# Routing and first tile of a mixture of experts: turned pairs, parted rows and first weights moved ahead

## Chip, cores and metric

The kernel runs on one core of a Trainium2 chip. The metric is the device time of one execution in microseconds (us). TensorE is called PE here (PEld is its weight load), VectorE DVE, ScalarE ACT, GpSimd POOL; SP is SyncE, which issues most transfers.

## The reference

The program runs two layers of a Perceiver on `x` (8 sequences of 64 rows, 512 wide): cross attention, self attention and a feed-forward part each. The change touches the feed-forward part of the first layer, a mixture of experts with low rank additions. For every normalised row `x`:

```
logits = x @ gate_w.T                     # 8 experts
top, where = two largest logits           # a pair of weights and a pair of experts
gates: softmax of the chosen logits along the sequence axis of 64 rows
for each of the two chosen experts e:
    u = x @ w_up.T   + 2 * (x @ up_A[e].T)   @ up_B[e].T      # 1408 hidden
    g = x @ w_gate.T + 2 * (x @ gate_A[e].T) @ gate_B[e].T
    h = silu(u) * g
    out += gate * (h @ w_down.T + 2 * (h @ down_A[e].T) @ down_B[e].T)
```

All arithmetic is in 32 bits. The kernel keeps large products close to that by parting each operand into a high part in fp32r and a low part, the remainder, and by adding three products of the parts.

## The kernel before

The 512 rows are four tiles of 128, the width of 512 is four chunks of 128, and the hidden width of 1408 is eleven tiles of 128. `expert_ffn` runs two stages, each a block of its own that ends with all engines meeting. `ffn_routing` is the first, `ffn_hidden` the second. Each engine has its own list of instructions in a block, in the order written, and engines wait for each other's semaphores only.

Routing. SP fetches the gate weights, a table, the low rank `A` matrices (`fr_an`) and, last, four pieces of `down_B` (`fr_bdn`). PE transposes all of these (L1706, L1710, L1714), then the normalised rows (L186), which ACT copies to `c.xT` (L199). PE computes the logits (L1721) and then, over all low ranks of all experts at once, the two low rank products, one for `up` and one for `gate` (L1727, four matmuls each). Meanwhile DVE finds the two largest logits and their places (`pair`). PE transposes these pairs (L1731), DVE copies them to `pairT` (L1775) and works out the gates with one Exp on ACT, and PE spreads experts and gates over 128 partitions (L1742: 16 small products, four to each of four results, the two of the expert numbers first). DVE makes the two masks `mk` from the experts (L1788), multiplies the low rank products by them (L1792 and L1793), subtracts (L1796), and copies the gates to `cb` (L1799).

Hidden. Weights come in two buffers by parity of the hidden tile: `wn` (rows of `w_up` and `w_gate`), `bn`, `adn`, `wdn`. SP issues the first two tiles' loads (six transfers each, L1905 to L1912) at the start of the block and then one tile whenever a buffer falls free. ACT copies the high part of `c.xT` (four chunks, L1996) and of four low rank inputs (`fh_in00` to `fh_in11`, L1999), DVE makes the low parts (`split`, L111). PE clears two accumulating banks with a product by zeros (L1937), and waits for all eight splits:

```python
for s in range(2):
    pe.matmul(LOW[s], zeros[:, :], a0[0][:, :], start=True, stop=True)
pe.wait_ge(x_done, DC + 4)
```

Then all engines follow the same written plan of steps, `plan`: a prologue, a loop over pairs of hidden tiles, and a last part. Capital letters are PE's, small ones those of ACT and DVE: `W` transposes weights and `w` parts them, `L`/`l` does the same for the low rank weights, `D`/`d` for the down projection, `U` and `G` are the two products (twelve matmuls for the rows, at L116 to L118, and three for each low rank input), `A` is the low rank part of the down projection. The prologue begins `W0 w0 W1 w1 L l U0 G0 W0 W1 w0 w1 U1 G1`. Silu is ACT's (L2017), the products with it are DVE's (L2070, L2072).

Of the kernel before, what the change touches and what calls it, by code (L numbers as in the profile page):

```python
# [14 lines left out]
F32 = mybir.dt.float32  # L15
F32R = mybir.dt.float32r
# [7 lines left out]
P = 128  # L24
# [84 lines left out]
def split(v, hi, lo, exact):  # L109

    return v.tensor_tensor(lo, exact, hi.bitcast(F32), ALU.subtract)  # L111
# [1530 lines left out]


def expert_ffn(nc, c, d):


    with Stage(nc, "ff") as st:
        ps = st.psum()
        cb = [st.sb(f"cb{s}", [P, B * S]) for s in range(2)]
        mk = [st.sb(f"mk{s}", [P, B * S]) for s in range(2)]  # L1650
        a0 = [st.sb(f"a0{k}", [P, B * S]) for k in range(2)]
        ad = [st.sb(f"ad{k}", [P, B * S]) for k in range(2)]
        bdT = st.sb("bdT", [P, D])
        ffn_routing(nc, c, d, ps, cb, mk, a0, ad, bdT)
        ffn_hidden(nc, c, d, ps, cb, mk, a0, ad, bdT)


def ffn_routing(nc, c, d, ps, cb, mk, a0, ad, bdT):
    with Stage(nc, "fr") as st:
# [26 lines left out]
        with nc.Block() as block:  # L1686
            @block.sync
            def _(sp):
                for dst, src in ((gw[:, :], d["L0_ffn_gate_w"]), (pick[:, :, :], c.tables["pick"]), (expert[:, :], c.tables["expert"]),
                                 (an[0][:, :], d["L0_ffn_up_A"].rearrange("e r d -> (e r) d")),  # L1690
                                 (an[1][:, :], d["L0_ffn_gate_A"].rearrange("e r d -> (e r) d"))):
                    sp.dma_start(dst, src).then_inc(loaded, 16)
                for t in range(DC):
                    sp.dma_start(bdn[:, t, :].rearrange("p (e r) -> p e r", e=E),
                                 d["L0_ffn_down_B"][:, t * P:(t + 1) * P, :].rearrange("e p r -> p e r")
                                 ).then_inc(loaded_b, 16)

            @block.gpsimd
# [4 lines left out]
            def _(pe):  # L1703
# [20 lines left out]
                pe.wait_ge(aT_done, 2)  # L1724
                for k in range(2):
                    for j in range(DC):
                        mm = pe.matmul(ps[:, 3 + k, :], aT[k][:, j, :], c.xT[:, j, :], start=(j == 0), stop=(j == DC - 1))  # L1727
                    mm.then_inc(a_ready, 1)
                pe.wait_ge(pairs_ready, 2)
                for k in range(2):  # L1730
                    mm = pe.transpose(ps[0:8, 7, k * P:(k + 1) * P], pair[:, k, :, :].rearrange("p t s -> p (t s)"),  # L1731
                                      c.ident[:, :])
                mm.then_inc(pairs_flipped, 1)

                pe.wait_ge(gates_ready, 1)
# [11 lines left out]
            def _(act):  # L1747
# [8 lines left out]
                act.activation(bdT[:, :], ps[:, 5, :], ACT.Copy).then_inc(bd_flipped, 1)  # L1756
                ln.scalar(act)
                act.wait_ge(exp_in, 1)
                act.activation(pairT[:, 0, :], pairT[:, 0, :], ACT.Exp).then_inc(exp_out, 1)

            @block.vector
            def _(v):
                ln.vector(v)
                v.wait_ge(logits_ready, 1)
                vec(v, v.tensor_copy(logits[:, :, :].rearrange("p t e -> p (t e)"), ps[:, 6, 0:T * E]))
# [35 lines left out]

def ffn_hidden(nc, c, d, ps, cb, mk, a0, ad, bdT):

# [4 lines left out]
    with Stage(nc, "fh") as st:  # L1808
        split_pair = lambda name, shape: [st.sb(f"{name}{i}", shape, F32R) for i in ("hi", "lo")]
        wn = [[st.sb(f"wn{u}{k}", [P, D]) for k in range(2)] for u in range(2)]  # L1810
        bn = [[st.sb(f"bn{u}{k}", [P, P]) for k in range(2)] for u in range(2)]
        adn = [st.sb(f"adn{u}", [P, P]) for u in range(2)]
        wdn = [st.sb(f"wdn{u}", [P, DC, P]) for u in range(2)]
        wT = [[split_pair(f"wT{u}{k}", [P, D]) for k in range(2)] for u in range(2)]
        bT = [split_pair(f"bT{u}", [P, 2 * P]) for u in range(2)]
        adT = [st.sb(f"adT{u}", [P, P]) for u in range(2)]
        wdT = split_pair("wdT", [P, HT, D])
        xT = split_pair("xT", [P, DC, B * S])
        low_in = [[split_pair(f"in{s}{k}", [P, B * S]) for k in range(2)] for s in range(2)]
# [5 lines left out]
        low = [st.sb(f"low{s}", [P, B * S]) for s in range(2)]  # L1825
        zeros = st.sb("zeros", [P, P])
        loaded = [st.sem(f"loaded{u}") for u in range(2)]
        loaded_d = [st.sem(f"loaded_d{u}") for u in range(2)]
        x_hi, x_done = st.sem("x_hi"), st.sem("x_done")
        w_hi, w_done = st.sem("w_hi"), st.sem("w_done")  # L1830
# [68 lines left out]
        with nc.Block() as block:  # L1899
            @block.sync  # L1900
            def _(sp):
                def load(u, m):
                    rows = bass.ds(m * P, P)
                    for k, w in enumerate((d["L0_ffn_w_up"], d["L0_ffn_w_gate"])):
                        sp.dma_start(wn[u][k][:, :], w[rows, :]).then_inc(loaded[u], 16)  # L1905
                    sp.dma_start(adn[u][:, :], d["L0_ffn_down_A"][:, :, rows].rearrange("e r h -> (e r) h")).then_inc(loaded[u], 16)
                    for k, w in enumerate((d["L0_ffn_up_B"], d["L0_ffn_gate_B"])):
                        sp.dma_start(bn[u][k][:, :].rearrange("p (e r) -> p e r", e=E),
                                     w[:, rows, :].rearrange("e p r -> p e r")).then_inc(loaded[u], 16)

                def load_down(u, m):
                    sp.dma_start(wdn[u][:, :, :], d["L0_ffn_w_down"][:, bass.ds(m * P, P)].rearrange("(t p) h -> p t h", p=P)  # L1912
                                 ).then_inc(loaded_d[u], 16)

                def reload(u, m):

                    sp.wait_ge(w_done, 3 * m - 3)
                    sp.sem_inc(apart, 1)
                    load(u, m)
                    sp.wait_ge(wd_done, m - 1)  # L1920
                    sp.sem_inc(apart, 1)
                    load_down(u, m)

                for u in range(2):
                    load(u, u)
                    load_down(u, u)
                with sp.Fori(0, STEPS) as i:
                    for u in range(2):
                        reload(u, 2 * i + (u + 2))
                reload(0, HT - 1)  # L1930

            @block.tensor
            def _(pe):

                pe.wait_ge(zeroed, 1)
                for s in range(2):
                    pe.matmul(LOW[s], zeros[:, :], a0[0][:, :], start=True, stop=True)  # L1937
                pe.wait_ge(x_done, DC + 4)

                def body(part, i, first):  # L1940
                    for off, op, k in plan(part):
# [15 lines left out]
                        if op in "UG":  # L1957
# [9 lines left out]
                            if k == 0 and m == 0:  # L1967
                                pe.wait_ge(w_done, 3 * h + 3)

                            matmul3(pe, bank, [a[:, m * P:(m + 1) * P] for a in bT[u]], [a[:, :] for a in low_in[k][m]],  # L1970
                                    start=False, stop=True, skip_group_check=True).then_inc(ready, 1)
# [20 lines left out]
            def _(act):  # L1992
                for sem in (silu_done, silu_done):
                    act.sem_inc(sem, 1)
                for j in range(DC):
                    act.activation(xT[0][:, j, :], c.xT[:, j, :], ACT.Copy).then_inc(x_hi, 1)  # L1996
                for s, ins in enumerate((a0, ad)):
                    for k in range(2):
                        act.activation(low_in[s][k][0][:, :], ins[k][:, :], ACT.Copy).then_inc(x_hi, 1)  # L1999

                def body(part, i, first):
                    for off, op, k in plan(part):
# [5 lines left out]
                        if op == "l":  # L2008
                            act.activation(adT[u][:, :], src[:, 2 * P:3 * P], ACT.Copy).then_inc(w_hi, 1)
                            act.activation(bT[u][0][:, :], src[:, 0:2 * P], ACT.Copy).then_inc(w_hi, 1)  # L2010
                        if op == "d":
                            act.activation(wdT[0][:, bass.ds(h, 1), :].rearrange("p a n -> p (a n)"), src, ACT.Copy
                                           ).then_inc(wd_hi, 1)
# [24 lines left out]
            def _(v):  # L2038
                for sem in (*free.values(), prod_done, prod_done):
                    v.sem_inc(sem, 1)  # L2040
                v.memset(zeros[:, :], 0.0).then_inc(zeroed, 1)
                parts = [(c.xT[:, j, :], [a[:, j, :] for a in xT]) for j in range(DC)] + [
                    (ins[k][:, :], [a[:, :] for a in low_in[s][k]]) for s, ins in enumerate((a0, ad)) for k in range(2)]
                for n, (exact, (hi, lo)) in enumerate(parts):
                    v.wait_ge(x_hi, n + 1)
                    split(v, hi, lo, exact).then_inc(x_done, 1)
                v.wait_ge(x_done, DC + 4)

                def body(part, i, first):
                    for off, op, k in plan(part):  # L2050
                        u, h = (off + 1) % 2, first + off
                        if op in "wld":
# [12 lines left out]
                            wait_copied(v, part, i, (off, op.upper(), k))  # L2065
                            v.sem_inc(wd_done if op == "d" else w_done, 1)
                        if op == "G":
                            v.wait_ge(silu_done, 2 * h + k + 3)
# [1390 lines left out]
```

## Time and profile before

| | |
|---|---|
| median of 3 runs | 2455.55 us (2453.12 to 2455.9) |
| profiled execution | 2456.55 us |
| its span, first to last instruction | 2454.6 us |
| routing stage | about 1061 to 1098 us of the span |
| hidden stage | about 1098 to 1247 us of the span |
| mean granted clock of PE | 0.957 of full speed |

Times in the rows are microseconds from the start of the span; a busy time is that of recorded instructions. A wait is put down to the engine and line that ended it.

### The profile page before, as it was taken

What the parts mean: (1) busy time and instruction counts of PE and PEld (TensorE: products, weight loads), DVE (VectorE), ACT (ScalarE), POOL (GpSimd) and SP (SyncE); (2) the same over time, 40 slices, a digit from 0 to 9 for tenths busy, and PEclk for the clock granted to TensorE, in tenths of its full rate; (3) what the DMA queues carried; (4) which work ended last, traced back from release to release, by engine and by line L of the source; (5) the groups of instructions that cost most, each with busy time, mean ns of one, the idle gap of its engine ahead of it and who ended that gap; (6) DMA issues with size and microseconds to landing.
All of it is one profiled execution on the core that took longest, in us unless ns stands there. A gap on an engine that the chain in (4) does not pass through costs nothing. (4 is left out here: it accounts for less than half of the span.)

```text
span 2454.6 us, 47417 instructions
## 1 busy us (share of the span) xinstructions
PE 2226.3 (91%) x16908; PEld 1760.0 (72%) x16908; DVE 1585.9 (65%) x2656; ACT 1181.0 (48%) x2263; POOL 1028.8 (42%) x708
## 2 busy tenths in 40 slices
PE   4699999999997999969989999999999998788866
PEld 2677777777774888847767788888888876666644
DVE  5358887788787333344432788888888884666563
ACT  2355656565653333313213676666667662333251
POOL 5159888888885000001110455455455560111320
PEclk8699999999998999979999999999999999899889
DMA  3000000001001222113221000000000001211200
GB/s 116 2 26 28 29 28 2 29 28 50 2 2 36 65 68 68 39 34 89 69 93 38 27 28 17 13 28 21 17 20 28 1 1 69 67 44 43 83 1 18
DMA packets 106426, 89.89 MB, mean 37 GB/s; under 512 B 33104, under 2 KB 86624, under 8 KB 106224
## 3 DMA queue, kind: packets, MB, share of 16 engines
q1 hardware_dynamic: 105936, 87.21, 11.7%
q8 instruction: 124, 2.03, 0.3%
q14 instruction: 78, 0.64, 0.1%
q0 software_dynamic: 288, 0.00, 0.0%
HBM read 86.15 MB, written 1.05 MB: 36 GB/s over the span
## 5 line engine op out<-in xcount | busy, mean ns | idle before, releaser
L2437 POOL TENSOR_TENSOR xT<-xT,x1b_ring 128x512 f32<-128x512 f32 (+1 forms) x176 | 248.1, 1410 | 212.1 <-ACT x1b_ring L2567 205.4
L1082 POOL TENSOR_TENSOR x0b_krstd<-x0b_krstd,minus_half 128x24 f32<-128x24 f32 x64 | 266.8, 4169 | 87.2 <-DVE x0b_krstd L1149 82.0
L1102 POOL TENSOR_TENSOR xT<-xT,x0b_ring 128x512 f32<-128x512 f32 (+1 forms) x167 | 233.5, 1398 | 31.4 <-ACT x0b_ring L1337 15.6
L111 DVE TENSOR_TENSOR x1b_plo<-x1b_ring,x1b_phi 128x512 fp32r<-128x512 f32 (+1 forms) x208 | 222.6, 1070 | 5.7 <-issue 4.8
L1337 ACT ACTIVATE x0b_ring<-x0b_ring 128x512 f32<-128x512 f32 (+1 forms) x208 | 131.0, 631 | 168.2 <-DVE x0b_ring L1167 160.7
L2582 ACT ACTIVATE x1b_ring<-x_ps,x1b_keymask 128x512 f32<-128x512 f32 (+1 forms) x208 | 142.9, 687 | 130.4 <-DVE xT L2509 125.6
L1180 DVE TENSOR_TENSOR x0b_ring<-x_ps,x0b_krstd 128x512 f32<-128x512 f32 (+1 forms) x208 | 142.6, 686 | 58.5 <-PE x_ps L942 56.5
L116 PE MATMUL x_ps<-x1b_qy,x1b_yT 128*128 128x512 f32 (+1 forms) x416 | 175.3, 421 | 4.7 <-ACT x1b_ring L2582 3.2
L2509 DVE SCALAR_TENSOR_TENSOR xT<-x_ps,x1b_keymask,xT 128x512 f32<-128x512 f32 (+1 forms) x176 | 131.3, 746 | 57.7 <-PE x_ps L118 56.5
L116 PE MATMUL x_ps<-x1b_phi,x1b_yv 128*128 128x512 f32 (+1 forms) x416 | 166.0, 399 | 1.5 <-ACT x1b_out_sb L2549 1.5
L118 PE MATMUL x_ps<-x1b_qy,x1b_yT 128*128 128x512 f32 (+1 forms) x416 | 163.9, 394 | 0.0
L117 PE MATMUL x_ps<-x1b_qy,x1b_yT 128*128 128x512 f32 (+1 forms) x416 | 163.8, 394 | 0.0
L118 PE MATMUL x_ps<-x1b_phi,x1b_yv 128*128 128x512 f32 (+1 forms) x416 | 163.4, 393 | 0.0
L117 PE MATMUL x_ps<-x1b_plo,x1b_yv 128*128 128x512 f32 (+1 forms) x416 | 162.5, 391 | 0.0
L2567 ACT ACTIVATE x1b_ring<-x1b_ring 128x512 f32<-128x512 f32 (+1 forms) x208 | 131.0, 630 | 63.9 <-DVE x1b_ring L2478 63.1
L1167 DVE TENSOR_TENSOR x0b_ring<-x0b_ring,x_ps 128x512 f32<-128x512 f32 (+1 forms) x208 | 140.9, 681 | 15.3 <-PE x_ps L958 4.1
L942 PE MATMUL x_ps<-x0b_qbd,x0b_kT 64*128 64x128 f32 x1664 | 150.0, 298 | 0.9 <-DVE x0b_ring L1180 0.5
L1190 DVE TENSOR_TENSOR xT<-xT,x0b_ring 128x512 f32<-128x512 f32 (+1 forms) x176 | 142.8, 811 | 6.1
L111 POOL TENSOR_TENSOR x1b_yv<-x_y,x1b_yv 128x256 fp32r<-128x256 f32 (+1 forms) x104 | 87.8, 844 | 131.5 <-ACT x1b_yv L2596 130.2
L2478 DVE TENSOR_TENSOR x1b_ring<-x1b_ring,x_ps 128x512 f32<-128x512 f32 (+1 forms) x208 | 140.8, 677 | 1.7 <-PE x_ps L2347 1.7
L2560 ACT ACTIVATE x1b_phi<-x1b_ring 128x512 fp32r<-128x512 f32 (+1 forms) x208 | 130.3, 626 | 6.9 <-PE x_ps L118 5.8
L942 PEld LDWEIGHTS x_ps<-x0b_qbd,x0b_kT 64*128 64x128 f32 x1664 | 110.0, 187 | 24.8 <-issue 6.5
(605 smaller groups left out, 5660.6 us busy)
## 6 DMA issues: line engine op xcount, KB each, us to landing
x_y<-in_ctx_dram SPq DMA_DIRECT2D x8, 1536.0 KB
x_y<-in_ctx_dram SPq DMA_DIRECT2D x24, 512.0 KB, 3.8
a_wn<-in_L_attn_W_Q_dram SPq DMA_DIRECT2D x16, 256.0 KB, 3.2
a_wn<-in_L_attn_W_K_dram SPq DMA_DIRECT2D x16, 256.0 KB, 3.6
a_wn<-in_L_attn_W_V_dram SPq DMA_DIRECT2D x16, 256.0 KB, 4.0
a_won<-in_L_attn_W_O_dram SPq DMA_DIRECT2D x16, 256.0 KB, 2.9
x1a_wq<-in_L_xattn_Wq_dram SPq DMA_DIRECT2D x8, 512.0 KB, 9.3
x1c_wo<-in_L_xattn_Wo_dram SPq DMA_DIRECT2D x8, 512.0 KB, 8.2
```

Source lines behind the costliest of these rows:

```text
L111: return v.tensor_tensor(lo, exact, hi.bitcast(F32), ALU.subtract)
L116: pe.matmul(out, lhs[0], rhs[0], start=start, stop=False, **kw)
L117: pe.matmul(out, lhs[0], rhs[1], start=False, stop=False, **kw)
L118: return pe.matmul(out, lhs[1], rhs[0], start=False, stop=stop, **kw)
L942: return pe.matmul(ps[:, S_BANKS[(TILES * seq + n) % len(S_BANKS)], i * P:(i + 1) * P], kT[rows, g, kt * P:(kt + 1) * P], qbd[rows, 2 * ha ...
L1082: ins = g_.tensor_tensor(r, r, c.minus_half[:, 0:8].unsqueeze(1).broadcast_to([P, whole, 8]), ALU.pow)
L1102: g_.tensor_tensor(total[half][0:m, :], old, src, ALU.add).then_inc(summed, 1)
L1167: v.tensor_tensor(slot, slot, ps[0:m, M_BANK, :], ALU.subtract).then_inc(shifted, 1)
L1180: v.tensor_tensor(slot.rearrange("p (h s) -> p h s", s=S), ps[0:m, S_BANKS[(TILES * seq + n) % len(S_BANKS)], :].rearrange("p (h s) -> p h ...
L1190: v.tensor_tensor(run[half][0:m, :], before, slot, ALU.max).then_inc(max_done, 1)
L2437: g_.tensor_tensor(total[half][0:m, :], old, src, ALU.add).then_inc(summed, 1)
L2582: act.activation(ring[0:m, key_slot(par, n, LIFE), :], ps[0:m, S_BANK + n % 2, :], ACT.Identity, bias=keymask[0:m, kt:kt + 1]).then_inc(ke ...
```

## The change

Five edits, all in these two stages. (1) In PE's list of routing, the transposes of the pairs move between the first low rank product and the second. (2) The parting of the normalised rows (`xT`, four copies on ACT and four splits on DVE) moves from the start of the hidden stage into routing, after the rows are transposed. (3) The twelve loads of the first two tiles' weights move from the start of the hidden stage to the end of SP's list in routing; their buffers and semaphores are held by a new class, `FirstWeights`, and live through both stages. (4) The zero products take `zeros` in fp32r and a chunk of the parted rows in place of `a0`. (5) The wait for all eight splits goes. The four low rank inputs are parted on ACT and DVE after the first `l` step, and PE waits for each part right before the low rank product that reads it.

```diff
+class FirstWeights:
+    def load(self, sp, u, m):
...
+    def load_down(self, sp, u, m):
...
 def ffn_routing(...):
...
+                for u in range(2):
+                    first.load(sp, u, u)
+                    first.load_down(sp, u, u)
...
                 pe.wait_ge(aT_done, 2)
-                for k in range(2):
+
+                def low_rank(k):
                     for j in range(DC):
                         mm = pe.matmul(ps[:, 3 + k, :], aT[k][:, j, :], c.xT[:, j, :], start=(j == 0), stop=(j == DC - 1))
                     mm.then_inc(a_ready, 1)
+                low_rank(0)
                 pe.wait_ge(pairs_ready, 2)
                 for k in range(2):
                     mm = pe.transpose(ps[0:8, 7, k * P:(k + 1) * P], pair[:, k, :, :].rearrange("p t s -> p (t s)"),
                                       c.ident[:, :])
                 mm.then_inc(pairs_flipped, 1)
+                low_rank(1)
...
                 ln.scalar(act)
+                act.wait_ge(ln.xT_done, T)
+                for j in range(DC):
+                    act.activation(first.xT[0][:, j, :], c.xT[:, j, :], ACT.Copy).then_inc(first.x_hi, 1)
...
                 ln.vector(v)
+                for j in range(DC):
+                    v.wait_ge(first.x_hi, j + 1)
+                    split(v, first.xT[0][:, j, :], first.xT[1][:, j, :], c.xT[:, j, :]).then_inc(first.x_done, 1)
...
 def ffn_hidden(...):
-        zeros = st.sb("zeros", [P, P])
+        zeros = st.sb("zeros", [P, P], F32R)
...
-                for u in range(2):
-                    load(u, u)
-                    load_down(u, u)
...
-                    pe.matmul(LOW[s], zeros[:, :], a0[0][:, :], start=True, stop=True)
-                pe.wait_ge(x_done, DC + 4)
+                    pe.matmul(LOW[s], zeros[:, :], xT[0][:, 0, :], start=True, stop=True)
...
+                            if part == "prologue":
+                                pe.wait_ge(x_done, DC + 2 * k + m + 1)
                             matmul3(pe, bank, [a[:, m * P:(m + 1) * P] for a in bT[u]], [a[:, :] for a in low_in[k][m]],
...
+                            if part == "prologue" and h == 0:
+                                high_inputs()          # ACT, in step "l"
...
+                            if part == "prologue" and op == "l" and h == 0:
+                                low_inputs()           # DVE, in step "l"
```

## Rows read from the trace of the kernel before

**Rows 1.** The page: PE's busy time, share of the span and instructions.
```profile
PE 2226.3 (91%) x16908; PEld 1760.0 (72%) x16908; DVE 1585.9 (65%) x2656; ACT 1181.0 (48%) x2263; POOL 1028.8 (42%) x708
```

**Rows 2.** Windows: stretch and length, busy time by engine, PE's clock, DMA share, GB/s.
```profile
1108.60:1206.00 97.40, 97.34 (x463) 76.62 (x463) 46.18 (x72) 27.90 (x58) 15.21 (x16) 1.00 0.37 87
```

**Rows 3.** Timeline of routing: start, length, engine, line, operation, idle time before and releaser.
```profile
1079.61 9.67 PE L1727 MATMUL ff_ps<-xT,fr_aT 128*128 128x512 f32 x16
...
1081.19 0.17 DVE L1773 CAST fr_pair<-fr_where 128x8 f32<-128x8 uint32 x1
...
1085.25 0.19 PEld L1727 LDWEIGHTS ff_ps<-xT,fr_aT 128*128 128x128 f32 x1 [0.24 <-issue]
...
1089.12 0.38 PE L1731 MATMUL ff_ps<-ident,fr_pair 128*8 128x128 f32 x2
...
1089.53 0.41 DVE L1775 COPY fr_pairT<-ff_ps 8x256 f32<-8x256 f32 x1 [8.18 <-PE ff_ps L1731]
...
1090.00 3.83 PE L1742 MATMUL ff_ps<-fr_pairT,fr_pick 8*128 8x128 f32 x32 [0.51 <-DVE fr_pairT L1775]
...
1091.65 1.39 DVE L1788 TENSOR_SCALAR ff_mk<-ff_ps,fr_expert 128x512 f32<-128x512 f32 x2
...
1097.40 0.68 DVE L1799 COPY ff_cb<-ff_ps 128x512 f32<-128x512 f32 x1
```

**Rows 4.** Timeline of the start of the hidden stage.
```profile
1098.51 2.19 ACT L1996 ACTIVATE fh_xThi<-xT 128x512 fp32r<-128x512 f32 x4 [7.60 <-PEq L1686]
...
1099.17 2.50 DVE L111 TENSOR_TENSOR fh_xTlo<-xT,fh_xThi 128x512 fp32r<-128x512 f32 x4
...
1099.24 3.78 PE L1937 MATMUL ff_ps<-ff_a,fh_zeros 128*128 128x512 f32 x4 [5.41 <-DVE fh_zeros L2041]
...
1102.16 0.61 ACT L1999 ACTIVATE fh_in11hi<-ff_ad 128x512 fp32r<-128x512 f32 x1
...
1104.22 1.94 PE L1955 MATMUL ff_ps<-ident,fh_wn 128*128 128x128 f32 x8 [1.20 <-DVE fh_in11lo L111]
...
1106.98 0.76 PE L116 MATMUL ff_ps<-fh_xThi,fh_wT00hi 128*128 128x512 f32 x1 [0.17 <-DVEq L2066]
...
1107.41 1.28 ACT L2017 ACT_TABLE_LOAD   x1
...
1107.91 0.42 DVE L111 TENSOR_TENSOR fh_bT0lo<-ff_ps,fh_bT0hi 128x256 fp32r<-128x256 f32 x1 [0.22 <-DVE fh_wT01lo L111]
1107.97 0.63 PE L118 MATMUL ff_ps<-fh_xThi,fh_wT00lo 128*128 128x512 f32 x1
...
1110.59 0.39 PE L116 MATMUL ff_ps<-fh_in00hi,fh_bT0hi 128*128 128x512 f32 x1
...
1111.47 0.60 ACT L2017 ACTIVATE xn<-ff_ps 128x512 f32<-128x512 f32 x1 [2.77 <-PE ff_ps L118]
...
1114.95 0.69 DVE L2070 TENSOR_TENSOR xn<-xn,ff_ps 128x512 f32<-128x512 f32 x1 [6.62 <-PE ff_ps L118]
```

**Rows 5.** Waits in routing: total, times, longest.
```profile
ACT fr_pairT L1759 <- DVE fr_pairT L1780: 17.1, 1, 17.1
DVE fr_logits L1765 <- PE ff_ps L1721: 12.9, 1, 12.9
```

**Rows 6.** Windows of both stages, for PE's clock (third number from the end).
```profile
1084.80:1094.80 10.00, 8.53 (x45) 5.53 (x43) 4.72 (x11) 0.31 (x1) 0.00 (x0) 1.00 0.00 0
...
1095.00:1108.40 13.40, 7.78 (x19) 4.55 (x20) 9.91 (x17) 7.01 (x13) 0.00 (x0) 0.50 0.63 147
```

**Rows 7.** Transfers: timeline of the last of routing, windows with the DMA share.
```profile
1063.41 3.06 SPq L1694 DMA_DIRECT2D fr_bdn<-in_L_ffn_down_B_dram  x4
...
1068.91 1.12 PE L1714 MATMUL ff_ps<-ident,fr_bdn 128*128 128x128 f32 x4 [0.15 <-DMA fr_bdn<-in_L_ffn_down_B_dram]
...
1068.00:1069.00 1.00, 0.84 (x5) 0.45 (x4) 0.00 (x0) 0.74 (x2) 0.00 (x0) 0.50 0.00 0
...
1099.00:1107.50 8.50, 6.88 (x16) 3.89 (x17) 6.25 (x11) 5.62 (x13) 0.00 (x0) 0.50 0.92 208
```

More of the change, by code:

```diff
@@ L1641, with __init__ @@
 ALPHA = 2.0
+class FirstWeights:
+    def __init__(self, st, d):
+        self.d = d
+        self.wn = [[st.sb(f"wn{u}{k}", [P, D]) for k in range(2)] for u in range(2)]
+        self.bn = [[st.sb(f"bn{u}{k}", [P, P]) for k in range(2)] for u in range(2)]
+        self.adn = [st.sb(f"adn{u}", [P, P]) for u in range(2)]
+        self.wdn = [st.sb(f"wdn{u}", [P, DC, P]) for u in range(2)]
+        self.xT = [st.sb(f"xT{i}", [P, DC, B * S], F32R) for i in ("hi", "lo")]
+        self.loaded = [st.sem(f"loaded{u}") for u in range(2)]
+        self.loaded_d = [st.sem(f"loaded_d{u}") for u in range(2)]
+        self.x_hi, self.x_done = st.sem("x_hi"), st.sem("x_done")
+    def load(self, sp, u, m):
+        d, rows = self.d, bass.ds(m * P, P)
+        for k, w in enumerate((d["L0_ffn_w_up"], d["L0_ffn_w_gate"])):
+            sp.dma_start(self.wn[u][k][:, :], w[rows, :]).then_inc(self.loaded[u], 16)
+        sp.dma_start(self.adn[u][:, :], d["L0_ffn_down_A"][:, :, rows].rearrange("e r h -> (e r) h")
+                     ).then_inc(self.loaded[u], 16)
+        for k, w in enumerate((d["L0_ffn_up_B"], d["L0_ffn_gate_B"])):
+            sp.dma_start(self.bn[u][k][:, :].rearrange("p (e r) -> p e r", e=E),
+                         w[:, rows, :].rearrange("e p r -> p e r")).then_inc(self.loaded[u], 16)
+    def load_down(self, sp, u, m):
+        sp.dma_start(self.wdn[u][:, :, :], self.d["L0_ffn_w_down"][:, bass.ds(m * P, P)].rearrange("(t p) h -> p t h", p=P)
+                     ).then_inc(self.loaded_d[u], 16)
 def expert_ffn(nc, c, d):
@@ L1653, in expert_ffn, with ffn_routing @@
         bdT = st.sb("bdT", [P, D])
-        ffn_routing(nc, c, d, ps, cb, mk, a0, ad, bdT)
-        ffn_hidden(nc, c, d, ps, cb, mk, a0, ad, bdT)
-def ffn_routing(nc, c, d, ps, cb, mk, a0, ad, bdT):
+        first = FirstWeights(st, d)
+        ffn_routing(nc, c, d, ps, cb, mk, a0, ad, bdT, first)
+        ffn_hidden(nc, c, d, ps, cb, mk, a0, ad, bdT, first)
+def ffn_routing(nc, c, d, ps, cb, mk, a0, ad, bdT, first):
     with Stage(nc, "fr") as st:
@@ L1799, in _, with ffn_hidden @@
                     v.tensor_copy(cb[s][:, :], ps[:, s, :])
-def ffn_hidden(nc, c, d, ps, cb, mk, a0, ad, bdT):
+def ffn_hidden(nc, c, d, ps, cb, mk, a0, ad, bdT, first_weights):
     with Stage(nc, "fh") as st:
         split_pair = lambda name, shape: [st.sb(f"{name}{i}", shape, F32R) for i in ("hi", "lo")]
[L1810 to L1813, printed above, removed]
+        wn, bn, adn, wdn = first_weights.wn, first_weights.bn, first_weights.adn, first_weights.wdn
+        xT, x_hi, x_done = first_weights.xT, first_weights.x_hi, first_weights.x_done
+        loaded, loaded_d = first_weights.loaded, first_weights.loaded_d
         wT = [[split_pair(f"wT{u}{k}", [P, D]) for k in range(2)] for u in range(2)]
@@ L1817, in ffn_hidden @@
         wdT = split_pair("wdT", [P, HT, D])
-        xT = split_pair("xT", [P, DC, B * S])
         low_in = [[split_pair(f"in{s}{k}", [P, B * S]) for k in range(2)] for s in range(2)]
@@ L1825, in ffn_hidden @@
         low = [st.sb(f"low{s}", [P, B * S]) for s in range(2)]
-        zeros = st.sb("zeros", [P, P])
-        loaded = [st.sem(f"loaded{u}") for u in range(2)]
-        loaded_d = [st.sem(f"loaded_d{u}") for u in range(2)]
-        x_hi, x_done = st.sem("x_hi"), st.sem("x_done")
+        zeros = st.sb("zeros", [P, P], F32R)
         w_hi, w_done = st.sem("w_hi"), st.sem("w_done")
@@ L1901, in _ @@
             def _(sp):
[L1902 to L1913, printed above, removed]
                 def reload(u, m):
@@ L1918, in reload @@
                     sp.sem_inc(apart, 1)
-                    load(u, m)
+                    first_weights.load(sp, u, m)
                     sp.wait_ge(wd_done, m - 1)
                     sp.sem_inc(apart, 1)
-                    load_down(u, m)
-                for u in range(2):
-                    load(u, u)
-                    load_down(u, u)
+                    first_weights.load_down(sp, u, m)
                 with sp.Fori(0, STEPS) as i:
@@ L1994, in _, with high_inputs @@
                     act.sem_inc(sem, 1)
[L1995 to L1999, printed above, removed]
+                def high_inputs():
+                    for s, ins in enumerate((a0, ad)):
+                        for k in range(2):
+                            act.activation(low_in[s][k][0][:, :], ins[k][:, :], ACT.Copy).then_inc(x_hi, 1)
                 def body(part, i, first):
@@ L2040, in _, with low_inputs @@
                     v.sem_inc(sem, 1)
[L2041 to L2047, printed above, removed]
+                v.memset(zeros[:, :].bitcast(F32), 0.0).then_inc(zeroed, 1)
+                def low_inputs():
+                    for s, ins in enumerate((a0, ad)):
+                        for k in range(2):
+                            v.wait_ge(x_hi, DC + 2 * s + k + 1)
+                            split(v, low_in[s][k][0][:, :], low_in[s][k][1][:, :], ins[k][:, :]).then_inc(x_done, 1)
                 def body(part, i, first):
```

## Prediction

> **What bounds the kernel now.** I read the page first: TensorE (PE) is busy nine tenths of the span [rows 1], so time can only be won where PE waits or does avoidable work. The diff touches one layer, the mixture of experts, and in it the routing stage and the first microseconds of the hidden stage. The stretches of the hidden stage come next: from 1108.6 to 1206 us PE is busy 97.34 of 97.40 us at full clock [rows 2]. The reader is to see that the loop over the hidden tiles leaves no hole, so that a start moved by x moves the layer's end by x; the next layer begins behind a barrier. All gain or loss must therefore come from the chain before 1107 us. The timeline of the routing stage [rows 3] shows that chain: low rank products on PE (L1727), pairs turned (L1731), a copy on VectorE (DVE, L1775), spreading products on PE (L1742), then DVE alone from 1091.65 to 1098.08 us. The timeline of the hidden stage's start [rows 4] goes on: PE begins at 1099.24 with the zero products (L1937, 3.78 us), stands still 1.20 us until the last split of inputs (`fh_in11lo`), and takes its first weights (L1955) at 1104.22. Waits [rows 5], granted clock [rows 6] and transfers [rows 7] say what else is near this chain.
>
> **Pairs turned between the products.** Before, 16 records of low rank products (two for each of the 8) precede the transposes. The eighth begins at 1085.25 us; from there to 1089.12 are nine records, 0.43 us each [rows 3]. So the first product of four ends at 1085.68. The pairs are ready at 1081.36, long before, so PE need not wait for them. The two transposes hold PE at most 0.38 us, of which I count 0.22, since the end of the row is the tail of the last result. The second product then runs 1085.90 to 1089.34 (8 x 0.43), and the DVE work on the gates, which takes from 1089.53 to about 1091.7 before [rows 3], now starts 3.4 us earlier and lies beside it. The spreading products start at 1089.34 in place of 1090.00. They take 3.83/32 = 0.12 us a record, eight records for each of the four spreads. DVE's first mask, formerly held by the gates until 1091.65, is now held by the first spread, to 1089.34 + 0.96 + 0.1 = 1090.4 (0.1 us for the semaphore, my estimate from the steps of rows 3), and the second mask by the second spread, to about 1091.36. Two masks take 1.39 us, so 0.70 each: they end at 1092.06 in place of 1093.04. All later DVE work follows at once. Gain 1.0 us. Bounds: 0.5 (the full 0.38 us for the transposes and only PE's own lead counted) and 1.35 (1091.65 less 1090.3, if the second spread did not hold DVE).
>
> **Start of the hidden stage.** The zero products become fp32r on both sides: one record each in place of two, and of the faster kind. The nearest row is the first pair of L116 and L117, same shape, same half clock, after a pause: 1106.98 to 1107.97, 0.99 us [rows 4]. The wait for all eight splits goes. From PE's start to its first weights: 1104.22 - 1099.24 = 4.98 us before, 0.99 after. Gain 3.99. Bounds: 1.2 if the zero products cost as before and only the wait went; 4.5 at full clock. I take 4.0, the row of the same type and clock.
>
> **Row splits moved to routing.** Four copies on ScalarE (ACT), 2.19 us, and four splits on DVE, 2.50 us [rows 4], now follow the last transposed rows. They end some 2.5 to 3 us after 1073.5, where ACT otherwise waits 17.1 us for the gates, and DVE 12.9 us for the logits [rows 5]; PE computes the logits meanwhile. What is queued behind them is the logits copy on DVE at 1079.8. Cost nothing; without that cover 2.5 us, which the waits exclude.
>
> **Four low rank inputs moved behind the first `l`.** ACT copies (0.61 us each, overlapping) now stand between `l` and the table load of 1.28 us at 1107.41, in before's times: they end near 1109.6, the load near 1110.9, and the first Silu is at 1111.47 [rows 4]. DVE splits follow `l` at 1108.33 and end near 1109.1, 1109.7, 1110.3 and 1110.9; PE wants the first at 1110.59, and DVE is otherwise idle to 1114.95 [rows 4]. The new waits of PE thus find their parts done. Queued behind them are the low rank products of U0, G0 and U1. At full clock from the start U0 would reach its part 0.8 us earlier, still behind 1109.1, and Silu could be 0.3 us late, which G0 on PE covers. Cost nothing, 0 to 0.5.
>
> **Twelve weight transfers moved to routing.** SP issues them after the four of `fr_bdn`, from 1066.47. PE waits for `fr_bdn` only 0.15 us at 1068.91, and the DMA engines are already idle from 1068 [rows 7]. The new ones begin to move bytes less than a microsecond before that. At the other end, the twelve keep the engines at 0.92 from 1099 to 1107.5 [rows 7], 7.8 us; if `fr_bdn` had to wait for all of them, the whole stage is that much later, since the normalised rows are transposed behind it in PE's queue. Bounds 0 and 7.8; I take 0.1, near the order of issue. Nothing on PE waited for these weights in the hidden stage beyond what it waited for the splits, so their own gain is nothing by itself; without the move they would take the place of the wait removed.
> The Trainium skill's page "DMA: Bandwidth & Descriptors" (Queues, rings and completion order) says that descriptors of one ring are consumed in order but that a later one may finish its write earlier. By it `fr_bdn` could lose a little to its successors, not all 7.8 us; no run here shows it yet, and the sum stays at 0.1.
>
> **Clock.** The granted clock is 0.50 (1.2 GHz) from 1095.0 to about 1108.6, after PE fell idle, and 1.00 (2.4 GHz) from then on [rows 2, 6]. U0 begins at 1106.98, so 1.6 us of it run slow, at a cost of half, 0.8. After the change PE starts at 1098.24 and U0 at 1098.24 + 0.99 + 2.76 = 1102.0. Rows offer two delays from the start of work to the rise: 5.2 us (1079.61 to 1084.8 in routing) and 9.4 us (1099.24 to 1108.6). The first puts the rise at 1103.4, slow for 1.4 us: 0.1 won. The second puts it at 1107.6: 2.0 lost. A rise ahead of U0 wins 0.8. PE now works without a hole from its start, as in routing, so I take 0.1 won.
>
> **Sum.** -1.0 - 4.0 + 0.1 - 0.1 = -5.0 us. The profiled execution took 2456.55 us (span 2454.6 and 1.95 around it), which is 1.0 above the median of 2455.55. So 2451.5 for its like, and 2450.5 against the median, 0.2% faster. What a measurement of this kernel tells from no change is 0.2% as well, 4.9 us: the forecast lies on that line.
>
> **Rivals.**
> 1. The clock rises late. For it: the zero products of 3.78 us, which come before the rise, are cut to one, and the only rise of this stage came 9.4 us after its start [rows 4, 6]. Against: that start had a hole of 1.20 us. Net -5.0 + 2.1 = -2.9: 2452.6. The Trainium skill's "TensorE: Matmul & The Clock Gate" (Part 1) speaks for it: the slow clock is the default and sustained activity releases it, at a moment that differs from run to run. Rows 6 agree that the level is slow after a pause and full after work.
> 2. The turn of the pairs brings nothing, because DVE is held by another spread or by slow products: -4.0, 2451.5. For it: DVE takes the masks in a row behind several semaphores. Against: the spreads' pace in rows 3.
> 3. `fr_bdn` is held up by the weights behind it. Sharing evenly costs 2 us: 2452.5. If it lands behind all twelve, +7.8 - 0.1 on the sum: 2458.2, slower than before. It turns a loss at 5.0 us of delay. Against: order of issue and the idle engines from 1068 [rows 7].
> 4. Zero products cost as before, only the wait is won: -2.2, 2453.3.
>
> **Chances.** Forecast as summed, give or take 1.5 us: 0.66. Late clock 0.10. Turn worth nothing 0.10. `fr_bdn` shared 0.04, behind all 0.02. Zero products 0.03. Something that none of these names, of either sign: 0.05. The forecast's own range is 2449.0 to 2452.0; the range to hold the time 8 times in 10 reaches over rivals 1 and 2 and, below, over the 0.8 us of an early clock, the 0.35 us of the better bound of the turn and the spread of the runs shown: 2448.5 to 2453.0. Of the forecast some two thirds lies over the line, since an early clock weighs in there: faster by over 0.2% 0.48, of which 0.02 is of the unnamed. Within 0.2%: the other third, rivals 1 to 4 (even the worst, 2458.2, is 0.1% slower): 0.49. Slower by over 0.2%: the rest of the unnamed, 0.03.
>
> **What the changed profile would show.** The pair transposes right behind eight low rank records and no idle time of PE ahead of the spreading products; first mask about 1.2 us earlier against the low rank start, waiting for PE and not for the gates; two records of zero products and then L1955's line at once, with no wait for a split; low rank parts of U0 without idle time before them; PE's wait for `fr_bdn` still near 0.15 us. It would be wrong if PE waited for `loaded`, if a low rank part came late on PE, or if the clock stayed at 0.50 through U0 and G0.

## The result

| | runs | median us | range us |
|---|---|---|---|
| before | 15 | 2453.12 | 2449.41 to 2459.85 |
| changed | 15 | 2447.68 | 2442.51 to 2454.55 |

Ratio 0.998, 95% interval 0.9973 to 0.9988: faster by 5.4 us between the medians. The forecast of 2450.5 and its difference of 5.0 point the right way, and the measured time lies 0.8 us under the range. Two later comparisons on other occasions (below) give 0.999 (0.9978 to 1.0001) and 0.9979 (0.9968 to 0.999). The mean of all 39 runs of the changed kernel is 2448.7 us, that of the 107 runs of the kernel before in the later series (95 shared ones and the 12 of e12) 2452.9: 4.2 us apart, give or take 1.1 (twice the standard error of the difference), or 0.17%.

The profiled executions differ by more, 2454.6 against 2443.8 us of span. The timeline of the changed kernel says how much of that is the change's. Routing of the changed kernel:

```profile
1068.70 1.11 PE L1748 MATMUL ff_ps<-ident,fr_bdn 128*128 128x128 f32 x4 [0.32 <-DMA fr_bdn<-in_L_ffn_down_B_dram]
...
1073.60 2.19 ACT L1799 ACTIVATE ff_xThi<-xT 128x512 fp32r<-128x512 f32 x4
...
1074.26 2.50 DVE L111 TENSOR_TENSOR ff_xTlo<-xT,ff_xThi 128x512 fp32r<-128x512 f32 x4 [7.69 <-ACT ff_xThi L1799]
...
1079.12 5.09 PE L1762 MATMUL ff_ps<-xT,fr_aT 128*128 128x512 f32 x8
...
1084.04 0.38 PE L1769 MATMUL ff_ps<-ident,fr_pair 128*8 128x128 f32 x2
...
1084.26 3.60 PE L1762 MATMUL ff_ps<-xT,fr_aT 128*128 128x512 f32 x8
...
1086.37 0.28 DVE L1829 TENSOR_TENSOR fr_pairT<-fr_pairT,fr_gsum 8x128 f32<-8x128 f32 x1
...
1087.79 3.83 PE L1781 MATMUL ff_ps<-fr_pairT,fr_pick 8*128 8x128 f32 x32
1089.06 1.57 DVE L1833 TENSOR_SCALAR ff_mk<-ff_ps,fr_expert 128x512 f32<-128x512 f32 x2 [2.42 <-PE ff_ps L1781]
...
1094.39 1.28 DVE L1844 COPY ff_cb<-ff_ps 128x512 f32<-128x512 f32 x2
```

The pairs are turned right after eight records of low rank products, the gates are done at 1086.65, more than a microsecond ahead of the spreads, and the first mask now waits for PE, no longer for the gates [rows 3]. Start of the hidden stage of the changed kernel, same view:

```profile
1096.83 1.22 PE L1961 MATMUL ff_ps<-ff_xThi,fh_zeros 128*128 128x512 f32 x2 [5.20 <-DVE fh_zeros L2068]
1097.84 1.91 PE L1978 MATMUL ff_ps<-ident,ff_wn 128*128 128x128 f32 x8
...
1100.54 0.77 PE L116 MATMUL ff_ps<-ff_xThi,fh_wT00hi 128*128 128x512 f32 x1
...
1102.04 0.69 DVE L111 TENSOR_TENSOR fh_in00lo<-ff_a,fh_in00hi 128x512 fp32r<-128x512 f32 x1
...
1103.08 1.28 ACT L2044 ACT_TABLE_LOAD   x1
...
1104.23 0.39 PE L116 MATMUL ff_ps<-fh_in00hi,fh_bT0hi 128*128 128x512 f32 x1
...
1105.11 0.60 ACT L2044 ACTIVATE xn<-ff_ps 128x512 f32<-128x512 f32 x1 [0.75 <-PE ff_ps L118]
```

The zero products take 1.01 us to the first weights, and no wait stands between [rows 4]. Windows of the changed kernel (PE's clock is the third number from the end):

```profile
1092.60:1102.60 10.00, 5.63 (x18) 4.59 (x19) 5.57 (x10) 3.37 (x8) 0.00 (x0) 0.51 0.00 0
1102.80:1200.00 97.20, 97.12 (x466) 76.47 (x465) 48.05 (x76) 29.37 (x59) 15.23 (x16) 1.00 0.37 87
```

The loop is as dense as before [rows 2], so the start's lead reaches the layer's end. The layer's last pair of low rank products for the output shows it, first before, then changed (timeline, PE):

```profile
1268.62 1.02 PE L1989 MATMUL ff_ps<-ff_bdT,fh_low 128*128 128x512 f32 x2
...
1262.30 1.02 PE L2014 MATMUL ff_ps<-ff_bdT,fh_low 128*128 128x512 f32 x2
```

From U0's first low rank part (1110.59 and 1104.23) to these it is 158.03 and 158.07 us, and 158.0 to 158.1 in each of the fourteen profiles of this document. To compare executions I cut the chain in two, from three marks each: the end of the first low rank product (eight records of L1762), DVE's last operation of routing, and U0's first low rank part on PE. **Tail** is the first stretch, **start** the second; **weights** is the part of the start up to the first weight transposes. Before: 1085.68, 1098.08 and 1110.59, so tail 12.40, start 12.51, weights 6.14. Changed: 1084.04, 1095.67 and 1104.23, so 11.63, 8.56 and 2.17. Together 24.91 against 20.19: 4.7 us. The rest of the 10.8 us lies outside. From the start of the logits to the end of the first low rank product the changed kernel took 10.4 us and the kernel before 12.1, 1.7 less, as it met the full clock earlier; in e5 and e10 below the changed kernel took 12.1 as well, so this is not the change's. Some 4.5 us lie in the later layers, whose code is the same.

### The profile page after: what moved, and what is told of

It is laid out like the page before. It is cut to its first block and busy times, and to the rows that moved or that the text cites. A ratio compares the mean times of both kernels' runs of the same rounds, so it can differ in the third digit from the quotient of the medians.

```text
span 2443.8 us, 47415 instructions
## 1 busy us (share of the span) xinstructions
PE 2218.9 (91%) x16906; PEld 1755.1 (72%) x16906; DVE 1586.9 (65%) x2656; ACT 1181.9 (48%) x2263; POOL 1029.2 (42%) x708
```

## Experiments

Each run has the three marks from one profiled execution, and its comparison with the kernel before on the same chip. Kernels measured together share its runs: 31 runs of before with median 2453.28 (e1 to e4), 32 with 2451.91 (e5 to e8), 32 with 2453.15 (e9 to e12).

| run | tail | weights | start | tail + start | median us | against before, interval |
|---|---|---|---|---|---|---|
| e1 turn only | 11.62 | 6.14 | 12.48 | 24.10 | 2450.22 | 0.9992 (0.9979 to 1.0005) |
| e2 no turn | 12.41 | 2.18 | 8.73 | 21.14 | 2446.10 | 0.9967 (0.9956 to 0.9977) |
| e3 loads late | 11.62 | 5.06 | 11.82 | 23.44 | 2448.09 | 0.998 (0.9969 to 0.9991) |
| e4 zeros in f32 | 11.63 | 4.73 | 9.94 | 21.57 | 2448.82 | 0.9986 (0.9975 to 0.9996) |
| e5 changed | 11.63 | 2.17 | 7.68 | 19.31 | 2450.93 | 0.999 (0.9978 to 1.0001) |
| e6 wait for all | 11.64 | 3.73 | 10.12 | 21.76 | 2449.32 | 0.9983 (0.9972 to 0.9993) |
| e7 filler | 11.63 | 1.72 | 6.77 | 18.40 | 2444.95 | 0.9975 (0.9963 to 0.9986) |
| e8 cb on ACT | 10.42 | 2.18 | 8.13 | 18.55 | 2445.42 | 0.9966 (0.9952 to 0.9981) |
| e9 combined | 9.82 | 2.86 | 8.40 | 18.22 | 2444.97 | 0.9967 (0.9951 to 0.9983) |
| e10 changed | 11.62 | 2.18 | 7.67 | 19.29 | 2448.21 | 0.9979 (0.9968 to 0.999) |
| e11 no turn | 12.41 | 2.17 | 8.21 | 20.62 | 2448.79 | 0.9981 (0.9971 to 0.999) |
| e12 before | 12.41 | 6.14 | 12.49 | 24.90 | 2452.53 | 0.9995 (0.9984 to 1.0007) |

Tail and weights repeat within 0.02 us wherever the code is the same; the start of the changed kernel varies by 0.9 (7.67 to 8.56) with the moment at which the clock rises.

**e1, e2, e11: the turn alone, and all but the turn.**

```diff
 e1, on the kernel before              e2, e11, on the changed kernel
...                                     ...
+low_rank(0)                            low_rank(0)
 pe.wait_ge(pairs_ready, 2)            +low_rank(1)
 (two transposes)                       pe.wait_ge(pairs_ready, 2)
+low_rank(1)                            (two transposes)
                                       -low_rank(1)
```

> The kernel before with the turn of the pairs alone. Measured from the end of the first low rank product on PE to the end of DVE's last copy in routing: 12.40 us before, 11.63 in the changed kernel. Theory (the turn is worth 0.8 us): 11.6, and the whole time falls by 0.8 us, less than a measurement tells. Rival 2 of the prediction (DVE is held by another spread): 12.4 and no change.

> The changed kernel with the turn undone. Theory: 12.4 us from the first low rank product's end to DVE's end in routing, the start of the hidden stage as in the changed kernel (DVE's end to first weight transposes 2.2 us against 6.14 before), whole time 4.2 to 4.6 us under the kernel before. Rival (most of the gain comes from the turn and from a clock that it wakes earlier): whole time less than 2 us under.

> The changed kernel with the turn undone, again beside the changed kernel. It came out 7.2 us under the kernel before by medians of 10 runs, where its stages account for 4. Theory (scatter): 2.5 to 6 us under the kernel before and not faster than the changed kernel by more than 1.5. Rival (the turn costs time somewhere else): 6.5 to 8 us under again.

Timeline of e1, at the turn, the masks, DVE's last copies and the first weights, which still wait for the last split:

```profile
1084.63 0.38 PE L1733 MATMUL ff_ps<-ident,fr_pair 128*8 128x128 f32 x2
...
1089.64 1.56 DVE L1791 TENSOR_SCALAR ff_mk<-ff_ps,fr_expert 128x512 f32<-128x512 f32 x2 [2.42 <-PE ff_ps L1745]
...
1094.97 1.28 DVE L1802 COPY ff_cb<-ff_ps 128x512 f32<-128x512 f32 x2
...
1102.39 1.94 PE L1958 MATMUL ff_ps<-ident,fh_wn 128*128 128x128 f32 x8 [1.20 <-DVE fh_in11lo L111]
```

The turn shortens the tail by 0.78 us, within 0.02 in every profile with DVE's list as it was; rival 2 falls. Undone, it gives 12.41 back while the start keeps its gain. In whole time e2 came out 7.2 us under the kernel before, beyond its expectation and faster than the changed kernel in the first comparison; the repeat, e11, came out 4.4 under, beside the changed kernel's 4.9. Its stages give 3.8 and 4.3. So the first figure was not borne out, and no run shows that the turn costs anything elsewhere.

**e3: loads back in the hidden stage.**

```diff
-                for u in range(2):             # end of SP's list in routing
-                    first.load(sp, u, u)
-                    first.load_down(sp, u, u)
+                for u in range(2):             # start of SP's list in the hidden stage
+                    first_weights.load(sp, u, u)
+                    first_weights.load_down(sp, u, u)
```

> The changed kernel with the twelve loads put back at the start of the hidden stage. Theory (without the move the loads take the place of the wait): PE stands still for the weights until about 5.4 us after DVE's last copy of routing (five transfers issued from 0.26 us on, the last at 2.1, 3.2 us to land), so the first weight transposes come 5.4 us after DVE's end instead of 2.2 and about 3.2 us of the gain is lost: whole time 2 us under the kernel before. PE's wait for down_B returns to 0.15 us from 0.32. Rival (the weights arrive in time anyway, the move is idle): 2.2 us and no loss.

```profile
1066.56 1.11 PE L1745 MATMUL ff_ps<-ident,fr_bdn 128*128 128x128 f32 x4 [0.15 <-DMA fr_bdn<-in_L_ffn_down_B_dram]
...
1092.24 1.28 DVE L1841 COPY ff_cb<-ff_ps 128x512 f32<-128x512 f32 x2
...
1095.59 0.66 SPq L1666 DMA_DIRECT2D ff_bn<-in_L_ffn_gate_B_dram  x1
...
1098.58 1.94 PE L1978 MATMUL ff_ps<-ident,ff_wn 128*128 128x128 f32 x8 [2.68 <-issue]
```

That is e3's timeline. PE stands still 2.68 us ahead of its first weights, where no wait for a split is left: 5.06 us after DVE's end in place of 2.17. The profile names no releaser, but PE's list waits there for the first tile's five transfers, and the last of these, issued at 1095.59, took 2.9 us to land, to 1098.49. The loads do take the place of the wait that was removed, and moving them is worth 2.9 of the 4.0 us. PE's wait for `fr_bdn` is 0.15, as in [rows 7]; with the loads behind it, 0.32. The whole time does not show the loss: 5.2 us under before, where tail and start account for 1.5, and even the slow end of its interval (0.9991) is 2.2. All four of this first series lie lower than their stages say (e1 by 2.3 us, e2 by 3.4, e3 by 3.7, e4 by 1.1). The repeat of e2 did not; why the series as a whole did is left open.

**e4 and e6: the zero products and the wait.**

```diff
 e4
-        zeros = st.sb("zeros", [P, P], F32R)
+        zeros = st.sb("zeros", [P, P])
-                    pe.matmul(LOW[s], zeros[:, :], xT[0][:, 0, :], start=True, stop=True)
+                    pe.matmul(LOW[s], zeros[:, :], a0[0][:, :], start=True, stop=True)
 e6 (ACT and DVE part the low rank inputs first, not behind "l")
+                pe.wait_ge(x_done, DC + 4)     # behind the zero products
```

> The changed kernel with the zero products of before (32 bit, two records each, 3.78 us). Theory: first weight transposes 4.9 us after DVE's end in routing instead of 2.2, 2.8 us of the gain lost. Clock rival: the longer products wake the clock sooner against U0, all of U0 runs at 1.00, and 0.9 us of that comes back, so 1.9 lost in the whole.

> The changed kernel with the wait for all inputs back: the four low rank inputs are parted first thing in the hidden stage and PE waits for the last of them. Theory: the fourth split ends 3.6 us after DVE's end in routing, so PE takes its first weights at 3.7 instead of 2.2: 1.5 us of the gain lost, as much as the parts one by one are worth. Rival (the zero products cover the splits): 2.2 and nothing lost.

e4's timeline:

```profile
1095.78 1.28 DVE L1844 COPY ff_cb<-ff_ps 128x512 f32<-128x512 f32 x2
...
1098.22 3.78 PE L1961 MATMUL ff_ps<-ff_a,fh_zeros 128*128 128x512 f32 x4 [4.20 <-DVE fh_zeros L2068]
1101.79 1.17 PE L1978 MATMUL ff_ps<-ident,ff_wn 128*128 128x128 f32 x8
...
1104.16 0.47 PE L116 MATMUL ff_ps<-ff_xThi,fh_wT00hi 128*128 128x512 f32 x1 [0.87 <-DVEq L2093]
...
1107.00 0.39 PE L116 MATMUL ff_ps<-fh_in00hi,fh_bT0hi 128*128 128x512 f32 x1
```

The old zero products cost 2.6 us up to the first weights (4.73 against 2.17), but the transposes behind them run in 1.17 in place of 1.91 us and no record of U0 is slow: at U0's low rank part only 1.4 us are lost against 8.56, or 2.3 against 7.68. The clock rival has its effect, of 0.3 to 1.2 us. In e6 the fourth split ends where it was expected and PE waits for it; waiting for parts one by one is worth 3.73 - 2.17 = 1.56 us:

```profile
1099.08 1.28 DVE L1844 COPY ff_cb<-ff_ps 128x512 f32<-128x512 f32 x2
...
1104.09 1.94 PE L1979 MATMUL ff_ps<-ident,ff_wn 128*128 128x128 f32 x8 [1.35 <-DVE fh_in11lo L111]
```

In whole time e6 lies 1.6 us under the changed kernel beside it (e5), where its stages put it 2.4 over: medians of ten or twelve runs do not settle parts of this size, and what each part is worth rests on the marks.

These three do not add up to 4.0, since each replaces the next: the loads hide behind the splits, and the splits behind the zero products.

**e5, e10, e12: the same kernels again.** No edit.

> The changed kernel itself, unedited, beside the same runs of the kernel before as the next three. Theory (the gain is the 5 to 6 us of the two stages, and single runs scatter by some 10 us with the clock of other stages): median 4.5 to 6 us under the kernel before, and the 10.8 us between the two profiled executions do not repeat. Rival (the change also speeds up later layers): 8 us or more.

> The changed kernel once more. 27 runs of it so far have a median of 2449.16, and 63 of the kernel before 2452.49. Theory (the gain is the 4.7 to 5.6 us that the two stages show, and medians of 10 to 15 runs scatter by a microsecond or two with the clock of other stages): median 3 to 6.5 us under the kernel before, between the first comparison (5.4) and the second (1.0). Rival (the stages' gain is given back later): 0 to 2 us.

> The kernel before, unedited, handed in as if it were a changed one: what a comparison by so many runs makes of no change at all. Theory (scatter by the clock): medians up to 2 us apart, interval around 1.000 of 0.001 either way. Rival (the measurement favours the second kernel): 2 to 3 us under itself.

Medians of the changed kernel lie 5.4, 1.0 and 4.9 us under those of before, while its tail and weights are the same every time and its two stretches together 4.7 to 5.6 us shorter. The 1.0 of e5 falls under its expectation. The kernel before against itself: 0.6 us apart, so nothing favours the second kernel. The 95 shared runs of before reach from 2445.71 to 2460.12 us and follow the granted clock: the 31 with a mean clock of 0.957 or less have a median of 2455.6, the 26 with 0.960 or more 2450.7 (correlation -0.75; the 39 of the changed kernel -0.84). Beside such a scatter, ten runs can only just see 5 us.

**e7, e8, e9: what is left.**

```diff
 e7 (e9 the same with two)
+                for n in range(4):             # PE, behind the spreads; nobody reads ps[:, 6]
+                    pe.matmul(ps[:, 6, :], aT[0][:, n % DC, :], c.xT[:, n % DC, :], start=True, stop=True)
 e8, e9
-                    v.tensor_copy(cb[s][:, :], ps[:, s, :])          # DVE
+                    act.activation(cb[s][:, :], ps[:, s, :], ACT.Copy)  # ACT, behind its Exp
 ...
 e9
+                vec(v, v.tensor_tensor(a1[0][:, :], mk[1][:, :], mk[0][:, :], ALU.subtract))
-                    ins = v.tensor_tensor(a1[k][:, :], ps[:, 3 + k, :], mk[1][:, :], ALU.mult)
+                    v.tensor_tensor(ad[k][:, :], ps[:, 3 + k, :], a1[0][:, :], ALU.mult)
 ...
-                    v.tensor_tensor(ad[k][:, :], a1[k][:, :], a0[k][:, :], ALU.subtract)
```

> The changed kernel with four 32 bit products of 512 columns added on PE after the spreads, whose results nobody reads, so that PE works on to about 0.6 us before DVE's end in routing. Theory (the pause of 5 us at half clock sets what the start of the hidden stage costs): clock 1.00 at the zero products, which take 0.5 instead of 1.0 us, transposes in half the time, U0 without slow records: 1.5 to 2 us saved. Rival (the clock falls in the 1.7 us that remain idle, or DVE and ACT hold the first weights): under 0.5 us saved.

> The changed kernel with the two copies of the spread gates (cb) moved from DVE's end in routing to ACT, which is idle. Theory (DVE alone sets the end of routing): the stage ends 1.2 us earlier, DVE's last operation being the subtraction, and all after it moves by 1.2 us. Rival (ACT's copies wait for PE's last spread and end as late): no change.

> The changed kernel with three additions: the cb copies on ACT, the difference of the masks taken once so that DVE needs five products and no subtractions of them in place of six operations, and two filler products on PE behind the spreads. Theory (DVE's chain and the clock are what is left): first low rank product's end to DVE's end in routing 9.9 us (11.63 in the changed kernel, less 1.2 and 0.6), DVE's end to U0's first low rank part 6.8 (8.56 and 7.68 in two executions of the changed kernel), together 3 us less than the changed kernel and 8 us less than before. Rival (the shorter tail lets the clock fall as before, or ACT's copies end last): 1.5 us less than the changed kernel.

e7, windows of the filler and of the stage's start, then its timeline:

```profile
1090.65:1094.30 3.65, 3.65 (x9) 1.44 (x8) 3.62 (x7) 0.00 (x0) 0.00 (x0) 1.00 0.00 0
1095.93:1101.50 5.57, 4.70 (x25) 3.92 (x26) 3.08 (x6) 4.35 (x9) 0.00 (x0) 1.00 0.00 0
```

```profile
1095.93 0.73 PE L1963 MATMUL ff_ps<-ff_xThi,fh_zeros 128*128 128x512 f32 x2 [1.57 <-DVE fh_zeros L2070]
1096.49 1.03 PE L1980 MATMUL ff_ps<-ident,ff_wn 128*128 128x128 f32 x8
...
1098.73 0.47 PE L116 MATMUL ff_ps<-ff_xThi,fh_wT00hi 128*128 128x512 f32 x1 [0.87 <-DVEq L2095]
```

With PE kept at work the clock holds at 1.00 over the pause of 1.57 us; the start takes 6.77 us, 0.9 to 1.8 less, where 1.5 to 2 were expected. Part of what the transposes win is lost again, since PE then waits 0.87 us for DVE's splits of the weights. e8 is as expected: DVE's end comes 1.21 us earlier. In e9 the tail is as expected (9.82), the start is not (8.40 against 6.8). Windows of e9, the spreads, the filler and the stage's start:

```profile
1087.97:1091.50 3.53, 3.53 (x32) 3.53 (x32) 2.16 (x3) 0.55 (x1) 0.00 (x0) 1.00 0.00 0
1091.74:1094.75 3.01, 3.00 (x5) 0.82 (x4) 2.31 (x4) 0.60 (x1) 0.00 (x0) 0.64 0.00 0
1095.89:1099.00 3.11, 3.11 (x12) 2.82 (x13) 0.29 (x1) 0.74 (x2) 0.00 (x0) 0.50 0.00 0
```

The clock fell during the filler, which therefore took 3.01 us, ended 0.70 after DVE's end (1094.05) and held the block open by as much: weights 2.86 in place of 2.17. So the rival of e9 holds in this execution: its chain is 1.1 to 2.0 us shorter than the changed kernel's, not 3. Still e9 has the shortest chain of all, 18.22 us, and the lowest median of its series, 3.2 us under the changed kernel beside it (2448.21) and 8.2 under before; its interval and that of the changed kernel overlap, so between the two only the stages tell.

## Why the prediction went as it did

**The bound** was right: the loop passed the start's lead on whole (158.03 and 158.07 us from U0's low rank part to the layer's last low rank products), and only the chain ahead of it changed.

**The turn** was sized at 1.0 us and is worth 0.78. The gates went out of the way as forecast. The spreads began 3.75 us after the first product's end where I had 3.66, and the masks took 1.57 us in place of 1.39, as the second waits for the second spread. That wait I had counted. The lag from PE's result to DVE I had put too low: the first mask began 0.3 us after the first spread's eight records (1087.79 + 0.96), where I had 0.1.

**The start** was sized at 3.99 us and is 3.97 (6.14 less 2.17), with zero products of 1.01 where I had 0.99. That the loads' own move is worth nothing by itself but stands in for the wait removed is what e3 shows.

**Row splits** and **low rank inputs** cost nothing, as forecast. DVE waits 2.54 us for the logits after its splits (its copy at 1079.30), and U0's first part was ready at 1102.73, 1.5 us before PE came to it.

**`fr_bdn`** lost 0.17 us (0.32 less 0.15) where I had 0.1; PE's wait is 0.28 to 0.38 us in the ten profiles with the loads ahead and at most 0.23 in the four without, so rival 3 falls. The Trainium skill's page "DMA: Bandwidth & Descriptors" (Queues, rings and completion order) says that descriptors of one ring are consumed in order, but that a later one may finish its write before an earlier one. The small loss of 0.17 us agrees with it.

**The clock** rose 5.6 us after PE's start in the first profile of the changed kernel (1096.83 to 1102.4) and found 1.9 us of U0, 0.1 us of it a loss against before (3.69 us from U0's start to its low rank part, 3.61 before). In e5 and e10 it rose 3.5 us after PE's start, some 0.2 us ahead of U0: 0.8 won. So both signs that I had bounded occur, and rival 1's 2.0 us did not. The Trainium skill's page "TensorE: Matmul & The Clock Gate" (Part 1) says that this moment differs from run to run. The traces agree, with 3.5 and 5.6 us. That 0.1 won lies between these two outcomes is luck, for my reason for it was a misreading. The 5.2 us from 1079.61 to 1084.8 is no delay from a start of work: PE had worked without a pause since 1073.59, on the logits, and for most of that time at half clock (the kernel before, timeline and windows):

```profile
1073.59 6.17 PE L1721 MATMUL ff_ps<-fr_gwT,xT 128*128 128x8 f32 x32 [0.69 <-ACT xT L199]
...
1075.00:1084.40 9.40, 9.40 (x29) 6.78 (x29) 1.46 (x15) 0.00 (x0) 0.00 (x0) 0.50 0.00 0
```

So in routing the rise came some 11 us after PE's last pause, later even than the 9.4 us of rival 1, and gave no ground for an early one.

**What failed is the last step, the sum set against the median of the three runs shown, with a range for it.** The difference of 5.0 us lies within what the runs show (4.2, give or take 1.1, over all; 4.7 to 5.6 in the stages). The median of three, 2455.55, did not stand for the kernel: 95 later runs have a median of 2452.53, three microseconds less. Against 2453.12, the median of 15 in the first comparison (the three among them), the same sum gives 2448.1, within 0.5 us of what was measured. So 2.4 of the 2.8 us between forecast and measurement are this base, and 0.4 the difference itself. That the difference came so close is partly luck: the second comparison gave 1.0, and inside the sum a turn 0.2 too large stands beside a clock that won up to 0.7 more than I had. I took three runs within 2.8 us for the scatter of the kernel, when its single executions reach over 14. And the range's lower end, 2 us under the forecast, was made of this change's own bounds (an early clock, a better turn) and of those three runs, although the rows on the clock already showed that 0.8 us hangs on one moment of one stage.

## What to carry to other kernels

Work out a small change as a difference, and test it by marks inside the trace: the tail and the way to the first weights repeat to 0.02 us where whole times scatter by 14. A median of three runs was off by 3 us, more than half of what this change is worth, so a range in absolute time must hold the scatter of the kernel first. Where three waits hide behind each other (zero products, splits, loads), taking one away shows the next, and only moving all three pays in full: with one of them left, 1.1 (e3) to 2.4 us (e6) of the 4.0 remained.

## What the runs showed of the hardware

PE's clock can fall while PE has no idle time. In e5 it fell during the spreads, 32 records that are only 8 rows deep, though low rank products at full clock ran right before them (windows of e5: the last low rank products, the spreads' two halves):

```profile
1087.10:1090.60 3.50, 3.50 (x10) 1.36 (x8) 1.67 (x6) 0.31 (x1) 0.00 (x0) 1.00 0.00 0
1090.65:1093.00 2.35, 2.35 (x22) 2.35 (x22) 1.01 (x2) 0.00 (x0) 0.00 (x0) 1.00 0.00 0
1093.00:1095.70 2.70, 2.70 (x14) 2.45 (x12) 2.67 (x5) 0.00 (x0) 0.00 (x0) 0.50 0.00 0
```

PE is busy in all of it, and the spreads took 5.09 us in place of 3.83; DVE's chain hid that, as the masks need only their first half. In e4, e6 and e10 they took 4.83 to 5.16 us in the same way. In routing of the kernel before, the clock stayed at 0.50 through 9.40 us in which PE was busy throughout (window of 1075.00:1084.40 above). In e9 the fall came just behind the spreads and undid the filler. Whether spreads of another form, or a filler between them, would hold the clock in every execution wasn't tried, and why it fell is not shown.
